# Second bias of a graph network's last layer: added to the kept rows by PoolE instead of through a three-row product on PE

## The chip, the cores and the metric

One Trainium2 chip, one core of it. The metric is the device time of one execution in microseconds (us). The engines are named as in the profile: PE (TensorE, with its weight loads as PEld), DVE (VectorE), ACT (ScalarE), POOL (GpSimd, PoolE) and SP (SyncE, which here only issues DMAs). A name with q at its end (SPq, POOLq) is the sequencer of that engine.

## What is computed

A graph of 50,000 nodes with 128 features each and 12,500 edges. Two graph attention layers, a sum with the input and a layer norm give x1. Then a message layer and a two-layer network give the result. The part that the change touches is the last one:

```python
def _L1_gnn_ref(x, edge_attr, W1, b1, W2, b2, eps, edge_index):
    ...
    agg = jax.ops.segment_sum(msg, dst, num_segments=x.shape[0])
    h = (1.0 + eps) * x + agg
    return jax.nn.relu(h @ W1 + b1) @ W2 + b2
...
x = _layernorm(x + _L1_gnn_ref(x, edge_attr_128, ...), axis=-1)
```

W1 is 128 x 256, W2 is 256 x 128, all float32. b2 holds 128 numbers, one for each feature. The x that enters here is x1, and it is used twice: in h, and in the sum ahead of the last layer norm.

## The kernel before

The program is written out by hand for each engine, with semaphores between them. It has four stages in order of time: the edges are sorted and the first attention layer's tables are made (up to about 300 us); attention layer 1; attention layer 2; the edges' messages are gathered, summed and added into agg_tab in DRAM (up to about 1740 us); and the network over all nodes (1740 to 2190 us), which is the stage of this case.

The network takes the 50,000 rows in CHUNKS = 98 chunks of 500 rows. A chunk is a tile of P = 125 partitions with U = 4 rows of D = 128 numbers each (the profile writes such a tile as 128x512). The function each_chunk runs an engine's step `network(n, k, e)` for n = 0 to 97: the first 8 and the last ones written out, the rest in a loop with 8 steps in its body; k is n modulo 8. The engines run the steps shifted against each other:

- SP loads x1's rows into bx (load_bx; eight slots, four in ax and four in ae) and agg's rows into ba (load_ba) six chunks ahead, and stores finished rows (put_out).
- DVE, step n: `hin_of(n + 3)` makes h = (1 + eps) * x1 + agg (L1278, two operands in SBUF); `y_bias_of(n - 1)` makes the layer norm's shift out of moment and rstd (L1283, 4 numbers a partition, two operands in SBUF); `result_sum(n)` adds PE's result in PSUM to the same rows bx (L1290), and takes statistics (L1294, L1299).
- PE, step n: `hidden(n + 1)`, two float32 products with 512 columns (L1537); `turn_hin(n + 2)`, four float32 transposes (L1530); `output(n)`, the second layer: a product that puts b2 into the bank pb[7] (L1542), then eight float32 products with 128 columns that add to it (L1545). A float32 product stands in the profile as two records, so L1545 has 16 a chunk and L1537 has 4.
- ACT, step n: two relus out of PSUM (L1811), the copy of the turned h (L1806), rstd (L1815, L1817), and the four scaled copies that make the output rows (L1823).
- POOL has no part in this stage; its last work is adding edge messages into agg_tab (L813).

pb[7] is a single bank: output(n) waits for y_sum, which result_sum(n - 1) raises, and result_sum(n) waits for y_psum, which output(n) raises.

b2 is float32, and the product at L1542 is bf16. So DVE splits b2 once, at 278 us, into three bf16 rows whose sum is b2 to float32's precision (L984 to L990, `part_step`), and ones16 (3 x 125 ones) is the other operand:

```python
te.matmul(pb[7][0:P, :], ones16[:], b2_parts[:].unsqueeze(1).broadcast_to([3, U, D]), start=True, stop=False)
```

Every later product of the bank then adds (start=False). Earlier in the program POOL has one elementwise operation of a similar size: `split_run` at L658, a subtraction of two operands in SBUF, 98 partitions by 512, 25 times.

Of the kernel before, what the change touches and what calls it, by code (L numbers as in the profile page):

```python
# [7 lines left out]
BF16 = mybir.dt.bfloat16  # L8
# [6 lines left out]
def build_gnn(nc, x, src, dst, edge_attr, W1g, a1g, W2g, a2g, W1m, b1m, W2m, b2m, epsm, out):  # L15
    N, D = x.shape
    E = src.shape[0]
    P = 128
    ROWS = 125
    T = E // ROWS  # L20
    U = 4
# [24 lines left out]
    with ctx:  # L46
        def sb(name, shape, dt=F32):
            return ctx.enter_context(nc.sbuf_tensor(name, shape, dt))

        def bank(name, shape, dt=F32):  # L50
            return ctx.enter_context(nc.psum_tensor(name, shape, dt))

        def sem(name):
            return ctx.enter_context(nc.semaphore(name))
# [24 lines left out]
        ident = sb("ident", [128, 128])  # L79
# [9 lines left out]
        pick_first = sb("pick_first", [P, P])  # L89
        not_last = sb("not_last", [P, 1])  # L90
        ln_eps = sb("ln_eps", [128, 1])
        ones16 = sb("ones16", [3, P], BF16)
        pb = [bank(f"pb{k}", [128, 512]) for k in range(8)]
        pool_step = sem("pool_step")
        pool_go = sem("pool_go")
# [88 lines left out]
        w1m = sb("w1m", [D, 2, 128])  # L184
        w2m = sb("w2m", [128, 2, D])
        b1 = sb("b1", [128, 2])
        b2 = sb("b2", [3, D])
        b2_rest = sb("b2_rest", [3, 3, D])
        b2_part = sb("b2_part", [3, 3, D], BF16)
        b2_parts = sb("b2_parts", [3, D], BF16)  # L190
        eps1 = sb("eps1", [128, 1])
        weights_loaded = sem("weights_loaded")
        weights_step = sem("weights_step")
        weights_ready = sem("weights_ready")
# [155 lines left out]
        bx = (ax, ae)  # L350
# [10 lines left out]
        post_bias = sb("post_bias", [P, 4, U])  # L361
        b_loaded = [sem(f"b_loaded_{k}") for k in range(8)]
        hin_ready = sem("hin_ready")
        hin_turned = sem("hin_turned")
        hin_t_ready = sem("hin_t_ready")
        hid_psum = sem("hid_psum")
# [63 lines left out]
        def each_chunk(engine, step):  # L430

            for n in range(8):
                step(n, n, 0)
            with engine.Fori(1, 1 + B_LOOPS) as eight:
                for k in range(8):
                    step(eight * 8 + k, k, eight)
            for n in range(8 + 8 * B_LOOPS, CHUNKS):
                step(n, n % 8, n // 8)

        def there(n, ahead_by):  # L440

            return not isinstance(n, int) or 0 <= n + ahead_by < CHUNKS
# [4 lines left out]
        def _(sp):  # L447
# [15 lines left out]
            sp.dma_start(w1m[:], W1m.rearrange("d (c f) -> d c f", c=2)).then_inc(weights_loaded, 16)  # L463
            sp.dma_start(w2m[:], W2m.rearrange("(c p) f -> p c f", p=128)).then_inc(weights_loaded, 16)
            sp.dma_start(b1[:], b1m.rearrange("(c p) -> p c", p=128), allow_slow_non_contiguous=True).then_inc(weights_loaded, 16)
            sp.dma_start(b2[:], b2m.partition_broadcast(3)).then_inc(weights_loaded, 16)
            sp.dma_start(eps1[:], epsm.partition_broadcast(128)).then_inc(weights_loaded, 16)
            for c, ends in enumerate((src, dst)):
                sp.dma_start(ekey_i[:, c, 0:U * E_WHOLE].rearrange("p (t u) -> p t u", u=U),
# [144 lines left out]
        def _(pool):  # L614
            gp = nc.gpsimd
# [25 lines left out]
                            pattern=[[0, P]], channel_multiplier=1)  # L641
            gp.affine_select(out=pick_first[:], in_=ones[0:P, 0:P], compare_op=ALU.is_equal, fill=0.0, base=0,
                            pattern=[[0, P]], channel_multiplier=1)
            gp.memset(ones16[:], 1.0)
            gp.memset(ln_eps[:], 1e-5)
            pool.wait_ge(zero_ready, 1)
            gp.affine_select(out=not_last[:], in_=zero[:, 0:1], compare_op=ALU.is_equal, fill=-4.0 * N, base=-(P - 1),
# [155 lines left out]
            def add_rows(turn, k, before_count):  # L803

                pool.wait_ge(last_ready, turn + 1)
                pool.sem_inc(pool_go, 1)
                pool.wait_ge(e_copied, turn + 1)
                pool.sem_inc(pool_go, 1)
                if before_count is not None:
                    pool.wait_ge(rows_out[1 - k], before_count * (16 * U) + put_before[2][1 - k])  # L810
                    pool.sem_inc(pool_go, 1)
                for j in range(U):
                    gp.indirect_dma_start(  # L813
                        out=agg_tab, out_offset=bass.IndirectOffsetOnAxis(ap=e_rows[:, k, j:j + 1], axis=0),
                        in_=e_sum[:, k, j], in_offset=None, compute_op=ALU.add).then_inc(rows_out[k], 16)
# [20 lines left out]
                edges(turn, turn % 2, turn // 2)  # L836
            add_rows(TURNS - 1, 0, TURNS // 2)

        @block.vector
        def _(dve):  # L840
            v = nc.vector
# [11 lines left out]
            for c in range(2):  # L853
                last = v.tensor_copy(pair_i[:, :, c], key_i[:, c])
# [12 lines left out]
            for h in range(2):  # L867
                last = v.tensor_tensor_scan(cum[:, h], ones[0:HH, 0:LO], deg[:, h], 0.0, ALU.mult, ALU.add)
# [8 lines left out]
            for h in range(2):  # L877
                last = v.tensor_scalar(cum[:, h], cum[:, h], base[:, h:h + 1], None, ALU.add)
# [91 lines left out]
            for k in range(2):  # L970
                v.tensor_tensor(wa_tmp[:, k], w1g[:], a1b[:, :, k * FH:(k + 1) * FH], ALU.mult)
                last = v.tensor_tensor(w2_tmp[:, k], w2g[:, :, 0:D],
                                       a2b[:, k * D:(k + 1) * D].unsqueeze(1).broadcast_to([128, C2, D]), ALU.mult)
            v.tensor_scalar(eps1[:], eps1[:], 1.0, None, ALU.add).then_inc(weights_step, 1)
            dve.wait_ge(weights_step, 1)
            for k in range(2):
                v.tensor_reduce(wa[:, k], wa_tmp[:, k], AX.X, ALU.add)
                last = v.tensor_reduce(w2g[:, :, D + k], w2_tmp[:, k], AX.X, ALU.add)

            def part_step(ins, n):  # L980
                ins.then_inc(weights_step, 1)
                dve.wait_ge(weights_step, n)

            part_step(v.tensor_copy(b2_part[:, 0], b2[:]), 2)  # L984
            part_step(v.tensor_tensor(b2_rest[:, 0], b2[:], b2_part[:, 0], ALU.subtract), 3)
            part_step(v.tensor_copy(b2_part[:, 1], b2_rest[:, 0]), 4)
            part_step(v.tensor_tensor(b2_rest[:, 1], b2_rest[:, 0], b2_part[:, 1], ALU.subtract), 5)
            part_step(v.tensor_scalar(b2_rest[:, 2], b2_part[:, 0], ident[0:3, 0:1], None, ALU.mult), 6)
            part_step(v.scalar_tensor_tensor(b2_rest[:, 2], b2_part[:, 1], ident[0:3, 1:2], b2_rest[:, 2], ALU.mult, ALU.add), 7)
            v.scalar_tensor_tensor(b2_parts[:], b2_rest[:, 1], ident[0:3, 2:3], b2_rest[:, 2], ALU.mult, ALU.add).then_inc(weights_ready, 1)  # L990


            dve.wait_ge(meta_loaded, 16)
# [291 lines left out]

            def result_sum(n, k):
                dve.wait_ge(y_psum, n + 1)
                if there(n, -4):
                    dve.wait_ge(y_out, n - 3)
                v.tensor_tensor(post_sum[:, k % 4].rearrange(flat), pb[7][0:P, :], bx[k // 4][:, k % 4].rearrange(flat),  # L1290
                                ALU.add).then_inc(y_sum, 1)
                dve.wait_ge(y_sum, n + 2)
                for j in range(U):
                    last = v.bn_stats(post_stat[:, j], post_sum[:, k % 4, j])  # L1294
                last.then_inc(ln_stats, 1)
                dve.wait_ge(ln_stats, n + (CHUNKS + TURNS + 1))
                dve.sem_inc(dve_go, 1)
                for j in range(U):
                    last = v.bn_aggr(post_moment[:, k % 4, j], post_stat[:, j])  # L1299
                last.then_inc(ln_moments, 1)  # L1300
# [14 lines left out]
        def _(pe):  # L1315
            te = nc.tensor
# [6 lines left out]
            with pe.Fori(0, TURNS) as turn:  # L1323
                for j in range(U):
                    pe.wait_ge(count_hot_ready, turn * U + (j + 1))
                    for h in range(2):
                        last = te.matmul(pb[0][0:HH, h * LO:(h + 1) * LO], hot[:, 0, j, h * HH:(h + 1) * HH],
                                         hot[:, 0, j, HI:], start=False, stop=False)
# [150 lines left out]
            for o, pick in ((0, pick_last), (2, pick_first)):  # L1479
                te.matmul(pb[2][0:P, o * T:(o + 1) * T], pick[:], s2_all[:], start=True, stop=True)  # L1480
                last = te.matmul(pb[2][0:P, (o + 1) * T:(o + 2) * T], pick[:], key_pad[:, 1:T + 1], start=True, stop=True)
# [44 lines left out]
            def turn_hin(n, k):  # L1526
                pe.wait_ge(hin_ready, n + 1)
                pe.wait_ge(hin_t_ready, n + 1)
                for j in range(U):
                    last = te.transpose(pb[4][:, j * P:(j + 1) * P], hin[:, k % 2, j], ident[0:P, 0:P])  # L1530
                last.then_inc(hin_turned, 1)

            def hidden(n):
                pe.wait_ge(hin_t_ready, n + 2)
                for c in range(2):
                    pe.wait_ge(hid_ready, n * 2 + (c + 1))
                    te.matmul(pb[5 + c][:, 0:G], w1m[:, c], hin_t, start=True, stop=True).then_inc(hid_psum, 1)  # L1537

            def output(n, k):
                pe.wait_ge(y_sum, n + 1)  # L1540
                pe.wait_ge(hid_ready, n * 2 + 4)
                te.matmul(pb[7][0:P, :], ones16[:], b2_parts[:].unsqueeze(1).broadcast_to([3, U, D]), start=True, stop=False)  # L1542
                for j in range(U):
                    for c in range(2):
                        last = te.matmul(pb[7][0:P, j * D:(j + 1) * D], hid[:, k % 2, c, j * P:(j + 1) * P], w2m[:, c],  # L1545
                                         start=False, stop=(j == U - 1 and c == 1))
                last.then_inc(y_psum, 1)

            def network(n, k, e):
                if there(n, 1):  # L1550
                    hidden(n + 1)
                if there(n, 2):
                    turn_hin(n + 2, k + 2)
                output(n, k)
# [312 lines left out]
```

## Time and profile before

| what | us |
|---|---|
| median of 3 runs | 2193.19 (2192.64 to 2193.57) |
| the profiled execution, its own time | 2192.56 |
| its span, first to last instruction | 2190.8 |
| network stage in it, from the first transpose of L1530 to the end | 1740.2 to 2190.8 |

The profiled execution lies 0.6 us under the median; 1.8 us of its time lie outside the span. In the profile a timeline row gives the start, the duration (of a merged row: from its first start to its last end), engine, line and operation, out<-in by tile names, and in brackets how long the engine was idle before it and what ended that. Tile names come without buffer numbers: `b_parts` is b2_parts, `agg` as an output of L1278 is hin, `ar<-pb,ax` at L1290 is post_sum. The granted clock of TensorE is a share of 2.4 GHz.

### The profile page before, as it was taken

To read this page: it belongs to the slowest core of one execution; us is meant where nothing else is said; L and a number is where in the kernel's file an instruction comes from. 1 tells how busy PE (TensorE), PEld (TensorE's weight loads), DVE (VectorE), ACT (ScalarE), POOL (GpSimd) and SP (SyncE) were. 2 spreads that over 40 slices of the span, in tenths; PEclk is the share of its full clock that TensorE was granted. 3 is DMA by queue.
4 is the path that set the end of the run, shared out by engine and by line. 5 is a ranking of instruction groups with operands and counts; after the bars stand their busy time and mean duration, and the time that the engine had idled before them with its cause. 6 is when DMAs were issued, how large, how long until landed. Compare 5 with 4: busy or idle time off the path is not lost.

```text
span 2190.8 us, 35353 instructions
## 1 busy us (share of the span) xinstructions
PE 1492.1 (68%) x8270; PEld 1084.3 (49%) x8270; DVE 1433.7 (65%) x4945; ACT 1108.9 (51%) x2948; POOL 1025.3 (47%) x979
## 2 busy tenths in 40 slices
PE   7566558888888888944445423443333499999998
PEld 3454435555556555633333323343333366666665
DVE  8999967777777777645454546555555366666665
ACT  0788736566666665623333311111111188888887
POOL 2566664554455555146666567777777400000000
PEclk9777769999999999965555555657666699999999
DMA  4578723333333333111111113333333455555553
GB/s 114 223 291 311 290 86 96 109 97 95 95 104 105 101 102 102 56 32 41 40 40 41 35 52 59 59 58 58 59 59 59 100 169 173 176 180 175 173 180 107
DMA packets 134581, 246.61 MB, mean 113 GB/s; under 512 B 33626, under 2 KB 47583, under 8 KB 131596
## 3 DMA queue, kind: packets, MB, share of 16 engines
q1 hardware_dynamic: 94540, 195.11, 25.8%
q0 software_dynamic: 40000, 51.04, 11.7%
q8 instruction: 15, 0.25, 0.0%
q14 instruction: 26, 0.21, 0.0%
HBM read 118.09 MB, written 123.17 MB: 110 GB/s over the span
## 4 chain that ended last, share of the span: by engine, by line
PE 43%; DVE 19%; issue 16%; POOL 9%; ACT 8%; DMA 2%; DVEq 1%; POOLq 0%; ACTq 0%; SPq 0%
PE pb L1545 9%; PE pb L1537 8%; POOL xs_room L799 5%; POOL agg_tab L813 4%; PE pb L1493 4%; PE pb L1405 4%; PE pb L1431 3%; PE pb L1416 3%; PE pb L1518 3%; PE pb L1417 3%; DVE a_stat L912 2%; PE pb L1494 2%; PE pb L1530 2%; ACT ar L1601 2%; DVE ar L905 2%
## 5 line engine op out<-in xcount | busy, mean ns | idle before, releaser
L701 POOL DMA_INDIRECT xin<-in_x_dram,slots_a x200 | 225.7, 1128 | 263.3 <-issue 238.3
L1518 PE MATMUL pb<-msg,same 128*128 128x128 f32 x800 | 152.6, 378 | 283.2 <-DVE msg L1255 252.0
L1518 PEld LDWEIGHTS pb<-msg,same 128*128 128x128 f32 x800 | 148.1, 290 | 287.4 <-issue 287.4
L799 POOL DMA_INDIRECT xs_room<-x_tab,slots_d x200 | 195.8, 979 | 63.0 <-issue 60.9
L1545 PE MATMUL pb<-w2m,hid_room 128*128 128x128 f32 x1568 | 201.1, 282 | 0.0
L1545 PEld LDWEIGHTS pb<-w2m,hid_room 128*128 128x128 f32 x1568 | 182.4, 192 | 22.2 <-issue 22.2
L1537 PE MATMUL pb<-agg,w1m 128*128 128x512 f32 x392 | 186.4, 598 | 1.5 <-ACT agg L1806 1.5
L813 POOL DMA_INDIRECT agg_tab<-xs_room,e_rows x100 | 157.6, 1576 | 39.0 <-issue 29.9
L1794 ACT COPY xs_room<-pb 128x512 f32<-128x512 f32 x25 | 14.6, 585 | 309.8 <-PE pb L1518 297.1
L1811 ACT ACTIVATE hid_room<-pb,b 128x512 f32<-128x512 f32 x196 | 134.7, 687 | 68.1 <-PE pb L1537 68.1
L1431 PE MATMUL pb<-w2g,xx_t 128*128 128x130 f32 x800 | 116.2, 288 | 72.0 <-issue 61.7
L1601 ACT ACTIVATE ar<-ar,a_bias,a_rstd 128x128 f32<-128x128 f32 x392 | 160.7, 482 | 0.2 <-DVE a_bias L924 0.2
L1823 ACT ACTIVATE xin<-ar,post_bias,post_rstd 128x128 f32<-128x128 f32 x392 | 160.1, 479 | 0.0
L1431 PEld LDWEIGHTS pb<-w2g,xx_t 128*128 128x128 f32 x800 | 98.4, 192 | 97.5 <-issue 92.9
L758 POOL DMA_INDIRECT x_tab<-x1s,slots_c x100 | 103.7, 1037 | 86.4 <-issue 71.3
L711 POOL DMA_INDIRECT g_tab<-g2s,slots_c x100 | 99.9, 999 | 84.4 <-ACT g2s L1680 52.9
L670 POOL DMA_INDIRECT meta_tab<-row_stage,move_idx x100 | 101.4, 1014 | 80.6 <-DVE move_idx L957 57.7
L1417 PE MATMUL pb<-agg,carry 128*128 128x512 f32 (+1 forms) x400 | 136.7, 424 | 0.0
L1405 PE MATMUL pb<-w1g,xt 128*128 128x512 f32 x200 | 116.0, 665 | 0.0
L748 POOL DMA_INDIRECT g<-g_tab,slots_b x100 | 96.6, 966 | 40.4 <-issue 34.1
L1416 PE MATMUL pb<-msg,same 128*128 128x512 f32 x200 | 109.8, 632 | 5.2 <-ACT agg L1665 5.1
L1493 PE MATMUL pb<-msg,same 128*128 128x129 f32 x104 | 41.4, 501 | 89.7 <-DVE msg L1148 63.3
(238 smaller groups left out, 3720.9 us busy)
## 6 DMA issues: line engine op xcount, KB each, us to landing
g_tab<-same SPq DMA_DIRECT2D x23, 1105.0 KB, 4.3
agg_tab<-same SPq DMA_DIRECT2D x29, 872.0 KB, 6.2
ax<-in_x_dram SPq DMA_DIRECT2D x98, 256.0 KB, 2.7
x_tab<-ar SPq DMA_DIRECT2D x98, 256.0 KB, 2.1
ar<-agg_tab SPq DMA_DIRECT2D x98, 256.0 KB, 2.9
out_dram<-xin SPq DMA_DIRECT2D x98, 256.0 KB, 2.2
ax<-x_tab SPq DMA_DIRECT2D x50, 256.0 KB, 2.7
ae<-x_tab SPq DMA_DIRECT2D x48, 256.0 KB, 2.7
```

What stands on the lines that cost most here:

```text
L701: gp.indirect_dma_start(out=rows[:, k, j], out_offset=None, in_=x, in_offset=bass.IndirectOffsetOnAxis(ap=slots_a[:, k, j, c:c + 1], axis= ...
L799: gp.indirect_dma_start(out=rows[:, k, j], out_offset=None, in_=x1_tab, in_offset=bass.IndirectOffsetOnAxis(ap=slots_d[:, k, j, c:c + 1], ...
L813: gp.indirect_dma_start(out=agg_tab, out_offset=bass.IndirectOffsetOnAxis(ap=e_rows[:, k, j:j + 1], axis=0), in_=e_sum[:, k, j], in_offset ...
L1405: te.matmul(pb[4 + j % 2][0:P, :], xt[:, 1, j * P:(j + 1) * P], w1g[:].rearrange("d h f -> d (h f)"), start=True, stop=True).then_inc(h_ps ...
L1416: te.matmul(o, same[:, j], m, start=True, stop=False)
L1417: last = te.matmul(o, carry[:, j], b, start=False, stop=True)
L1431: last = te.matmul(pb[3][0:P, 0:D + 2], xx_t[:, c], w2g[:, c], start=(c == 0), stop=(c == C2 - 1))
L1518: last = te.matmul(pb[k][0:P, j * D:(j + 1) * D], same4[:, k, i, j * P:(j + 1) * P], msg2[:, i, 0:D], start=(i == 0), stop=(i == U - 1))
L1537: te.matmul(pb[5 + c][:, 0:G], w1m[:, c], hin_t, start=True, stop=True).then_inc(hid_psum, 1)
L1545: last = te.matmul(pb[7][0:P, j * D:(j + 1) * D], hid[:, k % 2, c, j * P:(j + 1) * P], w2m[:, c], start=False, stop=(j == U - 1 and c == 1))
L1601: last = a.activation(ar[:, w, i, j], ar[:, w, i, j], ACT.Identity, bias=a_bias[:, w, i, j:j + 1], scale=a_rstd[:, w, i, j:j + 1])
L1823: last = a.activation(outb[:, k, j], post_sum[:, k, j], ACT.Identity, bias=post_bias[:, k, j:j + 1], scale=post_rstd[:, k, j:j + 1])
```

## The change

b2 is loaded as a row for each of the 125 partitions. A step on POOL adds it to the rows x1 in place, after h was made from them (it waits for hin_ready) and ahead of result_sum, which waits for x1b_ready. The product of the three rows, its operands and their preparation on DVE go, and the first product of each slice of pb[7] starts the sum.

```diff
-        ones16 = sb("ones16", [3, P], BF16)
...
-        b2 = sb("b2", [3, D])
-        b2_rest = sb("b2_rest", [3, 3, D])
-        b2_part = sb("b2_part", [3, 3, D], BF16)
-        b2_parts = sb("b2_parts", [3, D], BF16)
+        b2 = sb("b2", [P, D])
...
-            sp.dma_start(b2[:], b2m.partition_broadcast(3)).then_inc(weights_loaded, 16)
+            sp.dma_start(b2[:], b2m.partition_broadcast(P)).then_inc(weights_loaded, 16)
...
-            gp.memset(ones16[:], 1.0)
...
+            def network(n, k, e):
+                pool.wait_ge(hin_ready, n + 1)
+                gp.tensor_tensor(bx[k // 4][:, k % 4], bx[k // 4][:, k % 4], b2[:].unsqueeze(1).broadcast_to([P, U, D]),
+                                 ALU.add).then_inc(x1b_ready, 1)
+
+            each_chunk(pool, network)
...
-            part_step(v.tensor_copy(b2_part[:, 0], b2[:]), 2)
...
-            v.scalar_tensor_tensor(b2_parts[:], b2_rest[:, 1], ident[0:3, 2:3], b2_rest[:, 2], ALU.mult, ALU.add).then_inc(weights_ready, 1)
+            last.then_inc(weights_ready, 1)
...
             def result_sum(n, k):
                 dve.wait_ge(y_psum, n + 1)
+                dve.wait_ge(x1b_ready, n + 1)
...
-                te.matmul(pb[7][0:P, :], ones16[:], b2_parts[:].unsqueeze(1).broadcast_to([3, U, D]), start=True, stop=False)
                 for j in range(U):
                     for c in range(2):
                         last = te.matmul(pb[7][0:P, j * D:(j + 1) * D], hid[:, k % 2, c, j * P:(j + 1) * P], w2m[:, c],
-                                         start=False, stop=(j == U - 1 and c == 1))
+                                         start=(c == 0), stop=(c == 1))
```

On PE, in the body of the network's loop, one step of the kernel before and then one of the changed kernel (a row with x8 is eight products in a row; its line numbers are 5 or 6 lower in the changed kernel, since lines above went):

```order
L1536 ISA [waits hin_t_ready]
L1537 MATMUL pb<-agg,w1m 128x512 [waits hid_ready]
L1536 REGISTER_ALU
L1537 MATMUL pb<-agg,w1m 128x512 [waits hid_ready]
L1530 MATMUL pb<-ident,agg 128x128 [waits hin_t_ready,hin_ready]
L1530 MATMUL pb<-ident,agg 128x128 x3
L1541 REGISTER_ALU [waits y_sum]
L1542 MATMUL pb<-b_parts,ones 128x512 [waits hid_ready]
L1545 MATMUL pb<-w2m,hid_room 128x128 x8
```

```order
L1531 ISA [waits hin_t_ready]
L1532 MATMUL pb<-agg,w1m 128x512 [waits hid_ready]
L1531 REGISTER_ALU
L1532 MATMUL pb<-agg,w1m 128x512 [waits hid_ready]
L1525 MATMUL pb<-ident,agg 128x128 [waits hin_t_ready,hin_ready]
L1525 MATMUL pb<-ident,agg 128x128 x3
L1536 REGISTER_ALU [waits y_sum]
L1539 MATMUL pb<-w2m,hid_room 128x128 [waits hid_ready]
L1539 MATMUL pb<-w2m,hid_room 128x128 x7
```

The last transpose is now followed by the first product of the second layer, and the waits of the bias product moved to it. On DVE, one step of the loop body of the changed kernel:

```order
L1271 ISA [waits b_loaded_3]
L1272 SCALAR_TENSOR_TENSOR agg<-ax,eps,ar 128x512 [waits hin_turned]
L1276 REGISTER_ALU
L1277 SCALAR_TENSOR_TENSOR post_bias<-post_moment,post_rstd 128x4 [waits ln_rstd_ready]
L1281 REGISTER_ALU
L1284 REGISTER_ALU [waits x1b_ready,y_psum]
L1285 TENSOR_TENSOR ar<-pb,ax 128x512 [waits y_out]
L1289 BN_STATS post_stat<-ar 128x6 [waits y_sum]
L1289 BN_STATS post_stat<-ar 128x6 x3
```

Its order is that of before; only the wait for x1b_ready is new. On POOL, the end of the changed kernel's program around its loop (before, the program ended with the rows of L813):

```order
L809 DMA agg_tab<-xs_room,e_rows 50576x128 [waits last_ready,e_copied,rows_out_1]
L809 DMA agg_tab<-xs_room,e_rows 50576x128 x3
L838 TENSOR_TENSOR ax<-ax,b 128x512 [waits hin_ready] x4
L838 TENSOR_TENSOR ae<-ae,b 128x512 [waits hin_ready] x4
L431 UNCONDITIONAL_BRANCH
L431 ISA
L838 TENSOR_TENSOR ax<-ax,b 128x512 [waits hin_ready]
L837 REGISTER_ALU
```

POOL gets one addition a chunk, which stands behind its last message DMAs.

## Rows read from the trace of the kernel before

**Rows 1.** Busy times in a stretch of the stage: stretch, us, PE, PEld, DVE, ACT, POOL, clock, DMA, GB/s:

```profile
1750.00:2150.00 400.00, 400.00 (x2248) 274.43 (x2247) 247.34 (x986) 337.32 (x800) 0.00 (x0) 1.00 0.52 175
```

**Rows 2.** The chain that ended last, one chunk of it: start us, us, what:

```profile
1905.25 0.32 PE pb L1542
1905.57 1.98 PE pb L1545 x16
1907.55 1.72 PE pb L1537 x4
1909.27 0.44 PE pb L1530 x4
```

**Rows 3.** Timeline of ACT over one chunk:

```profile
1903.99 0.69 ACT L1811 ACTIVATE hid_room<-pb,b 128x512 f32<-128x512 f32 x1 [0.46 <-PE pb L1537]
1904.85 0.69 ACT L1811 ACTIVATE hid_room<-pb,b 128x512 f32<-128x512 f32 x1 [0.17 <-PE pb L1537]
...
1906.35 1.63 ACT L1823 ACTIVATE xin<-ar,post_bias,post_rstd 128x128 f32<-128x128 f32 x4
```

**Rows 4.** Timeline of DVE over the same chunk:

```profile
1903.22 0.69 DVE L1290 TENSOR_TENSOR ar<-pb,ax 128x512 f32<-128x512 f32 x1 [1.03 <-PE pb L1545]
...
1905.27 0.72 DVE L1278 SCALAR_TENSOR_TENSOR agg<-ae,eps,ar 128x512 f32<-128x512 f32 x1
1906.48 0.16 DVE L1283 SCALAR_TENSOR_TENSOR post_bias<-post_moment,post_rstd 128x4 f32<-128x4 f32 x1 [0.50 <-ACT post_rstd L1817]
1907.59 0.69 DVE L1290 TENSOR_TENSOR ar<-pb,ax 128x512 f32<-128x512 f32 x1 [0.94 <-PE pb L1545]
```

**Rows 5.** Timeline of PE over the same chunk:

```profile
1904.65 0.60 PE L1530 MATMUL pb<-ident,agg 128*128 128x128 f32 x4
1905.18 0.39 PE L1542 MATMUL pb<-b_parts,ones 3*128 3x512 bf16 x1
1905.50 2.05 PE L1545 MATMUL pb<-w2m,hid_room 128*128 128x128 f32 x16
1907.39 0.59 PE L1537 MATMUL pb<-agg,w1m 128*128 128x512 f32 x1
```

**Rows 6.** Timeline of PE in attention layer 1, transposes and a float32 product behind them:

```profile
388.16 0.60 PE L1392 MATMUL pb<-ident,xin 128*128 128x128 f32 x4
388.59 1.02 PE L1416 MATMUL pb<-msg,same 128*128 128x512 f32 x2
```

**Rows 7.** L1545's records of one chunk, ns min/median/max:

```profile
L1545 PE MATMUL pb<-w2m,hid_room x16: 274/275/377, 1905.5 to 1907.3; 128*128 128x128 f32 x16
```

**Rows 8.** All of POOL's L658 and of DVE's L949, ns min/median/max:

```profile
L658 POOL TENSOR_TENSOR xs_room<-xs_room x25: 1160/1167/1612, 60.2 to 262.7; 98x512 bf16<-98x512 f32 x25
...
L949 DVE TENSOR_TENSOR pos_i<-found x25: 163/586/1308, 68.6 to 270.9; 128x4 int32<-128x4 f32 x25
```

**Rows 9.** Timeline of the sorting stage, two places with an L658:

```profile
64.03 0.62 ACT L1608 CAST xs_room<-xs_room 98x512 bf16<-98x512 f32 x1 [1.42 <-DVE xs_room L937]
...
64.73 1.61 POOL L658 TENSOR_TENSOR xs_room<-xs_room 98x512 bf16<-98x512 f32 x1 [2.98 <-ACT xs_room L1608]
...
93.35 0.74 DVE L890 SCALAR_TENSOR_TENSOR xs_room<-pb,key,before 128x512 bf16<-128x512 f32 x1
...
93.88 1.17 POOL L658 TENSOR_TENSOR xs_room<-xs_room 98x512 bf16<-98x512 f32 x1
...
94.48 0.60 DVE L949 TENSOR_TENSOR pos_i<-found 128x4 int32<-128x4 f32 x1
```

**Rows 10.** Timeline of DVE, the last split of b2 and what follows:

```profile
280.01 0.34 DVE L990 SCALAR_TENSOR_TENSOR b_parts<-b_rest,ident 3x128 bf16<-3x128 f32 x1
282.37 0.27 DVE L999 TENSOR_SCALAR meta_i<-meta_in 128x200 int32<-128x200 int32 x1 [2.01 <-DMA meta_in<-meta_tab]
```

**Rows 11.** Timeline of SP at the program's start, the loads of a2 (128 KB) and b2:

```profile
5.76 0.90 SPq L462 DMA_DIRECT2D a2b<-in_L_gnn_a_dram  x1
...
9.08 0.34 SPq L466 DMA_DIRECT2D b<-in_L_gnn_b_dram  x1
```

More of the change, by code:

```diff
@@ L363, in build_gnn @@
         hin_ready = sem("hin_ready")
+        x1b_ready = sem("x1b_ready")
         hin_turned = sem("hin_turned")
@@ L978, in _ @@
                 last = v.tensor_reduce(w2g[:, :, D + k], w2_tmp[:, k], AX.X, ALU.add)
-            def part_step(ins, n):
-                ins.then_inc(weights_step, 1)
-                dve.wait_ge(weights_step, n)
-            part_step(v.tensor_copy(b2_part[:, 0], b2[:]), 2)
[L985 to L989, printed above, removed]
-            v.scalar_tensor_tensor(b2_parts[:], b2_rest[:, 1], ident[0:3, 2:3], b2_rest[:, 2], ALU.mult, ALU.add).then_inc(weights_ready, 1)
+            last.then_inc(weights_ready, 1)
             dve.wait_ge(meta_loaded, 16)
```

## The prediction

> **What bounds the kernel now.** I read the busy times by stretch first. Over 400 us of the network stage PE is busy for all 400, at the full clock of 2.4 GHz (share 1.00), while DVE is busy for 247, ACT for 337 and POOL for none [rows 1]. Then the chain of waits: in this stage it runs through PE alone, and a chunk of it is 0.32 + 1.98 + 1.72 + 0.44 = 4.46 us [rows 2]. The chunks repeat alike, 98 times. Then the timelines of the three engines over one chunk, for what PE's neighbours have left when PE gets faster. ACT idles 0.46 + 0.17 us a chunk for PE's L1537 [rows 3], and DVE idles 0.94 us for L1545 and 0.50 us for ACT [rows 4]. So every piece taken off PE shortens the chunk, until a ring through ACT or DVE takes over.
>
> **What goes on PE.** The bias product starts at 1905.18 and L1545 at 1905.50, which makes 0.32 us [rows 5]. But more than that goes with it, since its two borders cost time as well.
> - Ahead of it: the four transposes of L1530 start at 1904.65 and the product 0.53 us later [rows 5]. In attention layer 1, where a float32 record of 512 columns lasts the same 0.59 us as here, four transposes of the same shape are followed by such a product after 0.43 us [rows 5, 6]. The float32 successor costs 0.10 us less, and it too has semaphores ahead of it.
> - Behind it: the first record of L1545 lasts 377 ns, the median 275 [rows 7]. The extra 0.10 us is the first weight load, which lies bare. With a float32 predecessor I expect it hidden: in layer 1 the two records behind the transposes take 1.02 us together, which is 0.43 and 0.59, with no bare load in the first [rows 5, 6].
>
> So the chunk loses 0.32 + 0.10 + 0.10 = 0.52 us. The same from the parts that stay: L1537 1.72 [rows 2], transposes 0.43 [rows 6], L1545 from 1905.50 to 1907.39 less 0.10, so 1.79 [rows 5, 7]; sum 3.94, against 4.46. Each is made of differences of rounded rows, good to 0.02; I take 0.51. That is 98 x 0.51 = 50 us. The lower end is that both borders stay and only the piece of the chain goes: 98 x 0.32 = 31 us.
>
> A rule of the Trainium skill prices it lower. TensorE: Matmul & The Clock Gate, section "Back-to-back issue gap", gives a bf16 product of N columns N/2.4 + 2.5 ns, which is 216 ns for 512. By that alone the sum would be 21 us, an estimate from that page. The rows have the product's start and its follower's 0.32 us apart, so the trace does not agree that the columns are all of it.
>
> **What ACT has left.** ACT must do, from the start of the second relu to the end of the output copies, 1904.85 to 1907.98, which is 3.13 us, and ahead of it one relu of 0.69 us: 3.82 us a chunk [rows 3]. That is 0.12 below 3.94. The ring holds PE's pace, though its idle time nearly vanishes. Had I to add ACT's present wait of 0.17 for the second relu, it would come to 3.99; but that wait shrinks when the first relu comes late, so I leave it out.
>
> **What POOL adds.** One addition of 512 float32 numbers a partition, both operands in SBUF. The nearest row is L658: 1167 ns, 1612 at the longest [rows 8]. The partitions (125 for 98) lie side by side, so I take 1.17 us. Its ends: 0.72 us, DVE's time for L1278, the same kind of work [rows 4], and 1.61 us. POOL has no other work in the stage [rows 1] and may use 3.94 us a chunk. It runs when hin_ready comes, three chunks ahead of result_sum, so x1b_ready is always there in time, and the new wait costs DVE next to nothing.
>
> **What it does to DVE.** This is the part that could spoil the gain. L949 is four numbers a partition and lasts 163 ns when alone; beside an L658 it lasts up to 1308 [rows 8]. At 94.48 it ends at 95.08, and L658 at 95.05 [rows 9]: DVE stood until POOL was done. L890, with one large operand in PSUM and one in SBUF, runs 0.21 us into L658 and is over before it [rows 9], so it was not caught. In the changed stage POOL starts 0.08 us (ACT's cast ends at 64.65, L658 starts at 64.73 [rows 9]) after L1278 ends, which is at 1905.99, and runs until 1907.24. L1283 would start at 1906.48 [rows 4] and has two operands in SBUF: it is caught and ends at 1907.27, not 1906.64. The next L1290 starts when PE is done; in the shorter chunk that is 0.51 us earlier than 1907.59, at 1907.08. So L1290 comes about 0.2 us late. It has one operand in PSUM, as L890, and is not caught itself.
> - What is late next: y_sum, for which PE's next output waits. L1290 starts 0.20 us after L1537 starts and lasts 0.69 [rows 4, 5]; output starts 1.72 + 0.43 = 2.15 us after it. That leaves 1.2 us.
> - Does the lateness pile up? Each chunk adds 0.1 to 0.2 us, and POOL moves with it, since it starts off L1278. L1283 does not move: it hangs on ACT's rstd. After three or four chunks L1278 ends past 0.45 us late, L1283 is ready when POOL starts and goes ahead, and L1290 is back in time. The lateness swings between 0 and about 0.6 us, under the 1.2. Cost: 0.
>
> The Trainium skill has this as a rule against the change: SBUF — State Buffer, section "Who interferes with whom", says that a DVE instruction with two SBUF inputs and a GpSimd instruction that reads SBUF exclude each other for the whole instruction. By that rule, the trace agrees: L949 shows it with its 1308 ns.
>
> **Edits with no price.** DVE's seven splits of b2 end at 280.35, and DVE then idles 2.01 us for the load of meta_in [rows 10]: they are hidden, and their going gives 0; were that load in time, 2.3 us. The memset of ones16 goes too, one short POOL instruction in the setup: 0. b2's load grows from 1.5 to 62.5 KB; the 128 KB of a2 take SP 0.90 us to issue and b2 0.34 [rows 11], so at most 0.56 us, on a queue that runs far ahead of the sorting loop: 0. The traffic of the stage stays 768 KB a chunk; its rate rises by 4.45/3.94 and the DMA share from 0.52 to about 0.59 [rows 1].
>
> **Sum.** The profiled execution's own 2192.6 less 50 is 2142.6. It stands 0.6 us under the median of 2193.2, and the median less 50 is 2143.
>
> **Rivals.**
> - *Only the piece goes.* The borders stay, because it is the waits in front of L1545 or the change from transposes to products that makes them. For it: at the present borders something costs 0.10 each, and the trace of this stage has no transpose followed by L1545. Against it: layer 1's 0.43 us. 98 x 0.32 = 31 us, 2162; with the columns alone, half of a 512-column float32 record (1.72/4/2 = 0.215 us), 21 us, 2172. Chance 0.10. (The columns alone are what the page TensorE: Matmul & The Clock Gate of the Trainium skill counts.)
> - *DVE and POOL become a ring.* POOL catches L1283 each time, so that L1290 to the end of L1278 (2.77 us), 0.08, POOL's 1.17 and 0.06 for L1283 and the start of L1290 follow each other: 4.08 us a chunk, 0.37 less than now, 36 us, 2157. It needs L1283 to lose also when both are ready, for instance because ACT's rstd comes late with the statistics. Chance 0.07.
> - *Slower.* The same ring with a dearer addition. It decides from the price where the ring passes 4.46 + 0.05 us, which is an addition of 1.60 us. With L658's longest, 1.61, it is 4.52 us a chunk, 0.06 more than now: 2199. It needs both the long addition and the lost race every time; the median of L658's 25 is 1.17. Chance 0.02.
> - *It does nothing.* ACT's ring could stop it early (3.99 us if nothing gives), and that still gains 45 us, 2148, which lies inside my range. For no change at all the chunk would have to stay at 4.46, against PE's idle-free row. Chance 0.01.
>
> **How the numbers follow.** My forecast has a chance of 0.80. Its own range is 2140 to 2149: the sum's rounding below, ACT's ring above. To leave no more than 2 in 10 out with the other cases the range goes up to the ring with POOL, 2157. A measurement of this kernel can tell about 0.2% (4.4 us) from no change. Faster by more than that: 0.80 + 0.10 + 0.07 = 0.97. Within it 0.01. Slower 0.02.
>
> **What would show it.** The row of the bias product is gone; the chunk of the chain is 3.94 us; the transposes are followed by the second layer's product after 0.43 us, and its longest record is no more than about 280 ns. POOL's addition lasts 1.17 us. L1283's counterpart swings between 0.16 and some 0.8 us or waits, and PE does not wait for y_sum. ACT idles under 0.2 us a chunk. I am wrong if PE idles in the stage (then the ring with POOL or ACT), if the first product's record keeps 377 ns (the borders), or if POOL's addition lasts over 1.6 us.

## The result and the profile after

| | us |
|---|---|
| before, median of 4 runs | 2193.38 (2192.64 to 2194.38) |
| changed, median of 4 runs | 2144.14 (2142.46 to 2147.46) |
| ratio, 95% interval | 0.9777 (0.9760 to 0.9794) |
| changed, the profiled execution and its span | 2147.46, 2145.7 |

The changed kernel is 49 us faster; 50 were forecast. One thing that stands ahead of the prediction has to be put right: a chunk has 512 rows on 128 partitions, not 500 on 125 (125 is the height of the sorting stage's key tiles), and b2 as a row for each is 64 KB. No number of the sum used it.

Busy times of the changed kernel in a stretch of the network stage (columns as in [rows 1]):

```profile
1760.00:2110.00 350.00, 350.00 (x2130) 260.59 (x2129) 294.08 (x979) 331.12 (x796) 111.86 (x89) 1.00 0.59 200
```

PE is still busy throughout, at the full clock. ACT has gone from 84% to 95%, DVE from 62% to 84%, of which a part is standing at POOL's lock, and POOL from nothing to 32%. The chain that ended last, one chunk of it (compare [rows 2]):

```profile
1904.05 1.79 PE pb L1539 x16
1905.84 1.72 PE pb L1532 x4
1907.56 0.44 PE pb L1525 x4
1907.99 1.79 PE pb L1539 x16
```

The sum is 3.95 us against 4.46; the piece of 0.32 is gone and the second layer has shrunk from 1.98 to 1.79. The timeline of PE for the same chunk shows where (compare [rows 5]):

```profile
1903.45 0.60 PE L1525 MATMUL pb<-ident,agg 128*128 128x128 f32 x4
1903.89 1.95 PE L1539 MATMUL pb<-w2m,hid_room 128*128 128x128 f32 x16
1905.67 0.59 PE L1532 MATMUL pb<-agg,w1m 128*128 128x512 f32 x1
```

From the first transpose to the second layer it is 0.44 us where 0.53 led to the bias product, and the second layer takes 1.78 where it took 1.89. Its records, all of POOL's additions (those on ax and those on ae) and all of DVE's shifts (ns min/median/max):

```profile
L1539 PE MATMUL pb<-w2m,hid_room x16: 275/275/276, 1903.9 to 1905.6; 128*128 128x128 f32 x16
...
L838 POOL TENSOR_TENSOR ax<-ax,b x50: 1257/1268/1711, 1742.8 to 2125.7; 128x512 f32<-128x512 f32 x50
L838 POOL TENSOR_TENSOR ae<-ae,b x48: 1264/1268/1290, 1758.9 to 2117.7; 128x512 f32<-128x512 f32 x48
...
L1277 DVE SCALAR_TENSOR_TENSOR post_bias<-post_moment,post_rstd x98: 156/884/1269, 1759.4 to 2139.7; 128x4 f32<-128x4 f32 x98
```

No record of 377 ns is left [rows 7]. The weight loads of the second layer, before and now, show why:

```profile
1905.50 1.86 PEld L1545 LDWEIGHTS pb<-w2m,hid_room 128*128 128x128 f32 x16 [0.23 <-issue]
```

```profile
1903.78 1.87 PEld L1539 LDWEIGHTS pb<-w2m,hid_room 128*128 128x128 f32 x16
```

Before, the first load began with the first product's own record, at 1905.50, so it lay bare. Now it begins at 1903.78, 0.11 us ahead of the record at 1903.89, while the last transpose runs.

The shift L1277, 0.16 us by itself, has a median of 0.88. Three chunks in a row, DVE's h, the shift and result_sum, and POOL's addition, from the timeline:

```profile
1900.54 0.75 DVE L1272 SCALAR_TENSOR_TENSOR agg<-ax,eps,ar 128x512 f32<-128x512 f32 x1
...
1901.34 0.16 DVE L1277 SCALAR_TENSOR_TENSOR post_bias<-post_moment,post_rstd 128x4 f32<-128x4 f32 x1
1901.37 1.27 POOL L838 TENSOR_TENSOR ax<-ax,b 128x512 f32<-128x512 f32 x1 [2.82 <-DVE agg L1272]
...
1901.93 0.69 DVE L1285 TENSOR_TENSOR ar<-pb,ae 128x512 f32<-128x512 f32 x1 [0.43 <-PE pb L1539]
...
1904.77 1.27 POOL L838 TENSOR_TENSOR ax<-ax,b 128x512 f32<-128x512 f32 x1 [2.13 <-DVE agg L1272]
...
1905.28 0.78 DVE L1277 SCALAR_TENSOR_TENSOR post_bias<-post_moment,post_rstd 128x4 f32<-128x4 f32 x1 [0.59 <-ACT post_rstd L1811]
...
1905.98 0.68 DVE L1285 TENSOR_TENSOR ar<-pb,ae 128x512 f32<-128x512 f32 x1
...
1908.82 1.27 POOL L838 TENSOR_TENSOR ax<-ax,b 128x512 f32<-128x512 f32 x1 [2.78 <-DVE agg L1272]
...
1909.22 0.89 DVE L1277 SCALAR_TENSOR_TENSOR post_bias<-post_moment,post_rstd 128x4 f32<-128x4 f32 x1 [0.48 <-ACT post_rstd L1811]
```

In the first chunk DVE is late, so that the shift is ready as h ends. It starts 0.03 us ahead of POOL, is not caught, and result_sum is in time (it waits 0.43 us for PE). In the second POOL is first, and the shift ends with it, at 1906.06 to POOL's 1906.04. Then result_sum follows at once, a little late; in the third a little more. That swing, 0.16, 0.78, 0.89 and at times on to 1.2 us, goes through the stage: the shift is caught in 73 of the 98 chunks. As long as PE's chunks follow each other, result_sum is never more than 0.60 us late, and PE waits for y_sum in none of them.

Where the last microseconds are: the stage's first h comes at 1741.93 us in this execution and at 1739.36 before, with the same work ahead of it. And the granted clock at the stage's start (windows of the kernel before, then of the changed one; the last three columns are granted clock, DMA share, GB/s):

```profile
1745.00:1750.00 5.00, 4.18 (x17) 2.04 (x16) 0.75 (x1) 2.90 (x5) 0.00 (x0) 0.95 0.36 131
```

```profile
1745.00:1750.00 5.00, 4.33 (x9) 1.75 (x8) 0.74 (x2) 1.96 (x3) 2.35 (x2) 0.50 0.48 160
1750.00:1755.00 5.00, 5.00 (x17) 2.82 (x18) 0.02 (x1) 1.89 (x3) 1.26 (x1) 0.61 0.31 105
```

Before, PE was back at 2.4 GHz in the second of its chunks; here it stayed at 1.2 GHz for one more, 5.31 us where that takes 3.24. Both come and go from run to run (below). The clock is worth 2.1 us (5.31 less 3.24). That the rest of the 5 us between the profiled execution and the fastest is a later first h is not shown, since the fastest was not profiled.

### The profile page after: what moved, and what is told of

The parts are those of the page before. It is cut to its first block, busy times and chain, and to the rows that moved or that the text cites. A ratio compares the mean times of both kernels' runs of the same rounds, so it can differ in the third digit from the quotient of the medians.

```text
span 2145.7 us, 35382 instructions
## 1 busy us (share of the span) xinstructions
PE 1449.9 (68%) x8172; PEld 1079.0 (50%) x8172; DVE 1484.4 (69%) x4938; ACT 1103.7 (51%) x2948; POOL 1150.1 (54%) x1076
## 4 chain that ended last, share of the span: by engine, by line
PE 43%; DVE 20%; issue 17%; POOL 8%; ACT 8%; DMA 2%; DVEq 1%; ACTq 0%; POOLq 0%; SPq 0%
PE pb L1539 8%; PE pb L1532 8%; POOL xs_room L795 4%; PE pb L1400 4%; PE pb L1488 4%; POOL agg_tab L809 4%; PE pb L1513 3%; PE pb L1426 3%; PE pb L1412 3%; PE pb L1411 3%; DVE a_stat L916 2%; PE pb L1489 2%; PE pb L1525 2%; ACT ar L1595 2%; DVE ar L909 2%
## 5 line engine op out<-in xcount | busy, mean ns | idle before, releaser
L1539 PE MATMUL pb<-w2m,hid_room 128*128 128x128 f32 x1568 | 191.2, 275 | 0.8 <-DVE ar L1285 0.8
L1532 PE MATMUL pb<-agg,w1m 128*128 128x512 f32 x392 | 188.2, 603 | 1.3 <-ACT agg L1800 1.3
L838 POOL TENSOR_TENSOR ax<-ax,b 128x512 f32<-128x512 f32 x50 | 64.2, 1286 | 134.6 <-DVE agg L1272 134.6
L838 POOL TENSOR_TENSOR ae<-ae,b 128x512 f32<-128x512 f32 x48 | 60.9, 1269 | 130.3 <-DVE agg L1272 130.3
```

## The experiments

Each ratio is that of the variant's time to the time of the kernel before, run beside it, with its 95% interval. Each chunk time is the distance of two chunks' first transposes in the profile, its median over the stage. "..." marks what is left out of an edit.

**What makes the borders of the bias product dear?** The prediction took both borders off because the rows of attention layer 1 show none, and named no cause that it had tested. Of the 0.51 us that went, the product's columns are 0.216 (half of a float32 record's 0.43); the other 0.295 are borders. The first kernel is the one before, with the product widened by zero rows:

```diff
-        ones16 = sb("ones16", [3, P], BF16)
+        ones16 = sb("ones16", [128, P], BF16)
...
-        b2_parts = sb("b2_parts", [3, D], BF16)
+        b2_parts = sb("b2_parts", [128, D], BF16)
...
+            gp.memset(b2_parts[:], 0.0)
...
-            v.scalar_tensor_tensor(b2_parts[:], b2_rest[:, 1], ident[0:3, 2:3], b2_rest[:, 2], ALU.mult, ALU.add).then_inc(weights_ready, 1)
+            v.scalar_tensor_tensor(b2_parts[0:3], b2_rest[:, 1], ident[0:3, 2:3], b2_rest[:, 2], ALU.mult, ALU.add).then_inc(weights_ready, 1)
...
-                te.matmul(pb[7][0:P, :], ones16[:], b2_parts[:].unsqueeze(1).broadcast_to([3, U, D]), start=True, stop=False)
+                te.matmul(pb[7][0:P, :], ones16[:], b2_parts[:].unsqueeze(1).broadcast_to([128, U, D]), start=True, stop=False)
```

> The kernel before with its bf16 bias product kept, but over 128 rows (ones times b2's three parts, 125 rows of zeros) in place of 3. It asks what makes the two borders of that product dear: 454 less 394 is 0.51 us a chunk, of which its columns are about 0.216 (half of a float32 record's 0.43 us for 512 columns) and the borders 0.295. Theory A, the few rows: the borders go, the chunk is 3.94 + 0.22 = 4.16 us, the time 2193.4 less 98 x 0.295 = 2164.5. Theory B, the change between bf16 and float32: nothing goes, chunk 4.45, time 2193. Theory C, any product ahead of L1545 with the waits on it: chunk 4.45 as well.

Measured: 0.9869 (0.9853 to 0.9886) of the kernel before, 2162.58 us, chunk 4.156 where it was 4.454. PE's timeline:

```profile
1904.04 0.60 PE L1531 MATMUL pb<-ident,agg 128*128 128x128 f32 x4
1904.47 0.38 PE L1543 MATMUL pb<-b_parts,ones 128*128 128x512 bf16 x1
1904.69 1.95 PE L1546 MATMUL pb<-w2m,hid_room 128*128 128x128 f32 x16
```

The same product, bf16 between float32, with forty times the rows, costs 0.22 us instead of 0.51: 0.43 after the transposes, 0.22 to the next. A change of type is not the cause. Next, the float32 product over three rows:

```diff
-                te.matmul(pb[7][0:P, :], ones16[:], b2_parts[:].unsqueeze(1).broadcast_to([3, U, D]), start=True, stop=False)
+                te.matmul(pb[7][0:P, :], pick_first[0:3, :], b2[:].unsqueeze(1).broadcast_to([3, U, D]), start=True, stop=False)
```

> The kernel before with the bias product in float32 over 3 rows (a column mask that picks one of them, times b2 in float32). Its columns take two records of 0.216. Theory A, few rows make the borders: chunk 3.94 + 0.43 + 0.295 = 4.67 us, time 2193.4 + 98 x 0.216 = 2214.6. Theory B, the change of type makes them: chunk 3.94 + 0.43 = 4.37, time 2185.6. Theory C, any product there: 2214.6.

Measured: 1.0333 (1.0315 to 1.0351), 2265.23 us, chunk 5.19. And over 128 rows (the changed kernel without POOL's step, with this product in front of L1545's again):

```diff
+                te.matmul(pb[7][0:P, :], pick_first[:], b2[:].unsqueeze(1).broadcast_to([P, U, D]), start=True, stop=False)
```

> The float32 bias product over 128 rows (one row of ones, the others zero, times b2 in each row). Theories A and B both say that no border is left: chunk 3.94 + 0.43 = 4.37 us, time 2143 + 98 x 0.43 = 2185.3. Theory C, that any product with the waits makes borders: 4.67 us, 2214.

Measured: 1.0163 (1.0146 to 1.0180), 2227.03 us, chunk 4.80. Both expectations had one price wrong: a float32 product of 512 columns is two records of 0.43 us, so 0.86, not 0.43. I had halved a record that is already half of the product. With 0.86 the 128 rows give 3.94 + 0.86 = 4.80, as measured, and no border. Three rows add 0.39 to that, the 0.295 and another 0.10 between the product's own two records. The timelines, three rows and 128 (x11, since the view ended before the rest of the 16 records):

```profile
1906.13 0.60 PE L1530 MATMUL pb<-ident,agg 128*128 128x128 f32 x4
1906.66 1.12 PE L1542 MATMUL pb<-b,pick_first 3*128 3x512 f32 x2
1907.71 1.49 PE L1545 MATMUL pb<-w2m,hid_room 128*128 128x128 f32 x11
```

```profile
1903.69 0.60 PE L1516 MATMUL pb<-ident,agg 128*128 128x128 f32 x4
1904.13 1.02 PE L1528 MATMUL pb<-b,pick_first 128*128 128x512 f32 x2
1904.99 1.95 PE L1531 MATMUL pb<-w2m,hid_room 128*128 128x128 f32 x16
```

So in both types three rows have the borders and 128 have none; waits in front of the product are there in all four kernels. The few rows are the cause, neither the type nor the waits. Then two row counts between, in bf16, edited as the first kernel with 64 and 98 for 128.

> As the product over 128 rows, which took 2162.6 us with 4.16 us a chunk, but over 64. Are the borders a matter of fewer rows than its neighbours have, or of very few? If any smaller group of rows makes them: chunk 4.45 us, 0.99 to 1.00 of the kernel before. If only a group as small as 3 rows does: 4.16 us, 0.987. Theory A as it stands (fewer rows than the neighbours) says 4.45.

Measured: 1.0001 (0.9992 to 1.0011), 2192.32 us, chunk 4.457: the full borders.

> The same over 98 rows. If the number itself counts, borders stay and the chunk is 4.45 us. If rows are handled in coarse groups so that 98 fill the same ones as 128, they go: 4.16 us, 0.987 of the kernel before. The sorting stage has float32-free products over 98 rows between others over 128, which speaks for neither, since waits lie between them; I lean to the second.

Measured: 0.9873 (0.9857 to 0.9889), 2164.39 us, chunk 4.160: none. Timelines of 64 and 98 rows:

```profile
1906.62 0.60 PE L1531 MATMUL pb<-ident,agg 128*128 128x128 f32 x4
1907.16 0.39 PE L1543 MATMUL pb<-b_parts,ones 64*128 64x512 bf16 x1
```

```profile
1906.25 0.60 PE L1531 MATMUL pb<-ident,agg 128*128 128x128 f32 x4
1906.69 0.38 PE L1543 MATMUL pb<-b_parts,ones 98*128 98x512 bf16 x1
```

That the product has fewer rows than its neighbours is not enough, since 98 among 128 is free; somewhere between 64 and 98 the borders go. The weight loads go with them. Over 3 and 64 rows the load of the bias product and the first one of the second layer each begin within 0.01 us of their own product's record. Over 98 and 128 rows, in bf16, they begin 0.11 and 0.22 us ahead of it. The Trainium skill, TensorE: Matmul & The Clock Gate, section "Terms", has masks that select 32-row strips of the array: 98 rows reach into all four, 64 into two. The two runs fit that; that the line lies at 96 was not tried, and a line just above 64 rows would fit them as well.

**Does POOL's addition cost anything?** The changed kernel without it and without the wait for x1b_ready; b2 is left out of the result:

```diff
-            each_chunk(pool, network)
...
-                dve.wait_ge(x1b_ready, n + 1)
```

> The changed kernel without POOL's addition and without the wait for it; b2 is left out of the result. If POOL's addition is fully hidden, the time is that of the changed kernel, 2144 within 3, the chunk 3.94 us, and the shift of the layer norm lasts 0.16 us each time. If POOL's lock on DVE costs something after all, it is faster: up to 98 x 0.13 = 13 us if the lateness of 0.1 us a chunk reached PE.

Measured: 0.9783 (0.9767 to 0.9800), 2143.48 us, chunk 3.943, and the mean shift is 163 ns. No cost of the addition shows: the chunk is 3.943 with and without it. The changed kernel once more, next to three variants:

> The changed kernel once more, beside the next three on one chip. Expected 0.978 of the kernel before, as in its first runs, with the chunk at 3.94 us in the profile. What varies from run to run should lie ahead of the network stage (its first row came at 1737.7 to 1741.9 us in four profiles so far) and in whether PE's clock rises after the first or the second chunk, 2.1 us.

Measured: 0.9770 (0.9757 to 0.9784), 2142.43 us, chunk 3.942. In this profile the first h came at 1741.95 and the second interval of the stage was 3.24 us, the clock being back after the first chunk. Then the lock taken away, by letting POOL wait for the shift:

```diff
                 pool.wait_ge(hin_ready, n + 1)
+                if there(n, -4):
+                    pool.wait_ge(ln_bias_ready, n + (3 * TURNS - 3))
+                    pool.sem_inc(pool_go, 1)
```

> The changed kernel, but POOL's addition also waits for ln_bias_ready, so that it starts behind the shift of the same DVE step and never beside it. Theory of the prediction: the shift lasts 0.16 us in every chunk, where it was 0.8 to 1.2 in four of five, and the time is the same within 2 us, since DVE's lateness never reached PE. Rival: the lateness costs PE something that the profile does not show as a wait; then up to 5 us faster.

Measured: 0.9767 (0.9754 to 0.9781), 2142.06 us. The shift falls from a mean of 766 ns (median 884) to one of 163, and the time stays. From the groups of instructions by line:

```profile
L1280 DVE SCALAR_TENSOR_TENSOR post_bias<-post_moment,post_rstd 128x4 f32<-128x4 f32 x89 | 14.5, 163 | 43.9 <-ACT post_rstd L1814 42.8
```

So DVE's standing at the lock was never on the path. And the addition put on DVE, behind h, with POOL idle:

```diff
-            each_chunk(pool, network)
...
+                dve.wait_ge(hin_ready, n + 1)
+                v.tensor_tensor(bx[k // 4][:, k % 4], bx[k // 4][:, k % 4], b2[:].unsqueeze(1).broadcast_to([P, U, D]),
+                                ALU.add).then_inc(x1b_ready, 1)
```

> The changed kernel with the addition on DVE, right behind the one that makes h, and none on POOL. DVE's work of a chunk grows by about 0.7 us, from some 2.8 to 3.5, under PE's 3.94. Theory: what counts is that the product left PE, not where the addition went; the chunk stays 3.94 us and the time within 3 us. Rival: DVE has become so full that result_sum comes late; then y_sum makes PE wait, and the chunk is 4.0 to 4.2 us, 6 to 25 us slower.

Measured: 0.9777 (0.9764 to 0.9790), 2143.31 us, chunk 3.942. POOL is not needed for the gain; DVE had room, too.

**Where would it cost?** POOL's addition replaced by a longer one on unused rows, b2 left out of the result. POOL here also waits for its own addition of the chunk before, which had ended by then. First 1024 numbers a partition:

```diff
-                gp.tensor_tensor(bx[k // 4][:, k % 4], bx[k // 4][:, k % 4], b2[:].unsqueeze(1).broadcast_to([P, U, D]),
+                if there(n, -1):
+                    pool.wait_ge(x1b_ready, n)
+                gp.tensor_tensor(xs_all[:, 10240:11264], xs_all[:, 8192:9216], xs_all[:, 9216:10240],
                                  ALU.add).then_inc(x1b_ready, 1)
```

> The changed kernel with POOL's addition replaced by one of 1024 numbers a partition on unused rows, at the same place and with the same signal; b2 is left out of the result. The addition of 512 lasts 1.27 us, so this one about 2.45. Where does POOL's lock on DVE begin to reach PE? Theory of the prediction: a caught shift now makes result_sum 1.3 us late in one step, y_sum comes 0.20 + 1.3 + 0.69 = 2.2 us after PE's L1532 where PE needs it at 2.15; then POOL starts late, the shift goes first and the lateness is gone. So PE waits 0.1 to 0.3 us in every second or third chunk: 3 to 15 us over the changed kernel's 2143, up to 2158. Rival, the ring of the prediction: the shift is caught every time, and 2.77 + 0.08 + 2.45 + 0.06 = 5.36 us a chunk give 2143 + 98 x 1.42 = 2282.

Measured: 0.9852 (0.9836 to 0.9869), 2160.06 us; the addition 2.36 us. The expected alternation came: chunks of 3.94 and 4.18 us by turns, and 4.6 now and then, 17 us in all, 2 above the upper end. In the chunks of 4.6 PE waits up to 0.46 us for result_sum. The caught shift and what follows, on DVE:

```profile
1904.97 1.89 DVE L1279 SCALAR_TENSOR_TENSOR post_bias<-post_moment,post_rstd 128x4 f32<-128x4 f32 x1 [0.57 <-ACT post_rstd L1813]
1906.79 0.68 DVE L1287 TENSOR_TENSOR ar<-pb,ae 128x512 f32<-128x512 f32 x1
```

Then 1536 numbers, edited alike:

> The same with 1536 numbers a partition, about 3.65 us, still under PE's chunk of 3.94. Theory: a caught shift makes result_sum 2.5 us late, PE waits about 1.2 us for y_sum in every second chunk, 98 / 2 x 1.2 = 60 us over 2143, so 2200, slower than the kernel before; POOL alone would need 3.73 a chunk and is not the bound. Rival, the ring: 2.77 + 0.08 + 3.65 + 0.06 = 6.56 us a chunk, 2400. Rival, no effect below 3.94: 2143.

Measured: 0.9837 (0.9821 to 0.9854), 2155.78 us; the addition 3.45 us, chunk 4.08. This is not what I expected, which was 2200: the longer addition costs 13 us, no more than the shorter one, and in the profiles less (a mean chunk of 4.08 against 4.12). DVE's and then POOL's timeline:

```profile
1905.73 2.05 DVE L1274 SCALAR_TENSOR_TENSOR agg<-ax,eps,ar 128x512 f32<-128x512 f32 x1
1907.70 0.15 DVE L1279 SCALAR_TENSOR_TENSOR post_bias<-post_moment,post_rstd 128x4 f32<-128x4 f32 x1
1907.78 0.68 DVE L1287 TENSOR_TENSOR ar<-pb,ae 128x512 f32<-128x512 f32 x1
```

```profile
1903.78 3.45 POOL L840 TENSOR_TENSOR xs_room<-xs_room 128x1536 f32<-128x1536 f32 x1 [0.63 <-DVE agg L1274]
1907.86 3.44 POOL L840 TENSOR_TENSOR xs_room<-xs_room 128x1536 f32<-128x1536 f32 x1 [0.63 <-DVE agg L1274]
```

Now it is h (L1274) that the lock catches, 2.05 us for 0.72, until 1907.78, POOL being done at 1907.23. The shift's operands are there by then and it goes through at once, and POOL starts beside its end. PE stands at its transposes, whose first weight load waits for h, 0.39 us in this chunk:

```profile
1907.83 0.64 PEld L1527 LDWEIGHTS pb<-ident,agg 128*128 128x128 f32 x4 [0.39 <-DVE agg L1274]
```

It is a ring of the addition, 3.45, and 0.63 for the rest of h and the signal: 4.08 us, steady. With 1024 the lock hit the shift instead, for which result_sum and with it PE waits.

**Could the start of the stage be had cheaper?** PE idles 14.4 us ahead of it, and its granted clock falls to 0.50 meanwhile. The changed kernel with filler products in that gap:

```diff
+            for i in range(56):
+                te.matmul(pb[7][0:P, 0:448], ident16[:, 0:P], hot[:, i % 2, 0, 0:448], start=True, stop=True)
             turn_hin(0, 0)
```

> The changed kernel with 56 bf16 products of 448 columns put on PE ahead of the network stage, where PE idles some 14 us; their results go to pb[7] and are overwritten. If they hold the clock at 2.4 GHz until the stage begins, its first three chunks lose the 3.0 us that they have over 3.94 in the profile (5.37 + 5.31 + 4.17 less 3 x 3.94), and the time is 2 to 3 us under the changed kernel. If the clock is still at 1.2 GHz through them, they last 56 x 0.37 = 21 us and delay the stage by up to 7 us.

Measured: 0.9771 (0.9757 to 0.9784), 2142.54 us, beside 2142.43 for the changed kernel on the same chip: nothing to be told apart, and the 2 to 3 us expected did not come. The filler ran at the full clock, but ended at 1738.5, and PE idled 3.22 us until the first transpose. Three stretches:

```profile
1735.00:1740.00 5.00, 3.55 (x19) 1.64 (x17) 0.00 (x0) 0.00 (x0) 1.55 (x1) 1.00 0.40 43
1740.00:1745.00 5.00, 2.56 (x7) 1.30 (x8) 2.37 (x3) 0.58 (x1) 3.20 (x2) 0.84 0.87 286
1745.00:1750.00 5.00, 4.29 (x13) 1.92 (x13) 0.75 (x1) 2.59 (x5) 2.66 (x3) 0.82 0.50 158
```

The clock fell once more inside the stage, so the filler did not hold it. In the profile the first interval is 4.70 us where it was 5.35, and the second 3.28, the 3.24 that the changed kernel has where its clock comes back early. Other profiles (the changed kernel's second, and the variants with the lock removed or the addition on DVE) had that early return without any filler. From the stage's first transpose to the end it is 400.1 us with the filler, 400.7 in the changed kernel's second profile, with the early return, and 403.0 in its first, without. So the filler is worth 0.6 us at most against an early return, too little for these medians to tell.

## Why the prediction was right, and where it was off

- **What bounds it.** PE alone in the stage, before and after: borne out by the chain, and by the three placings of the addition, on POOL, on DVE or nowhere, that give the same chunk.
- **The sum on PE.** 0.32 + 0.10 + 0.10, with 3.94 us a chunk forecast and 3.943 measured; the two borders went as the rows of attention layer 1 said. Its reason was wrong, though. It put the gain on the float32 successor and predecessor, and its rival put the borders on the waits or on the change from transposes to products. The float32 product over three rows keeps the borders, and the bf16 product over 128 rows has none behind the same waits and transposes. The layer 1 rows were the right model because their product has 128 rows, which the prediction did not look at.
- **The columns alone.** With 98 or 128 rows the product costs 0.21 to 0.22 us (chunk 4.16 against 3.94), so with such a product the change would have gained 21 us. That is the 216 ns for 512 columns that the Trainium skill gives, TensorE: Matmul & The Clock Gate, section "Back-to-back issue gap". With 3 or 64 rows it costs 0.51 us, and the trace does not agree with that figure.
- **ACT.** It did not bind, but its account was off twice. ACT over one chunk of the changed kernel (compare [rows 3]):

```profile
1903.65 0.69 ACT L1805 ACTIVATE hid_room<-pb,b 128x512 f32<-128x512 f32 x1 [0.17 <-PE pb L1532]
...
1905.15 1.64 ACT L1817 ACTIVATE xin<-ar,post_bias,post_rstd 128x128 f32<-128x128 f32 x4
1906.73 0.69 ACT L1805 ACTIVATE hid_room<-pb,b 128x512 f32<-128x512 f32 x1
```

  The wait of 0.17 us for the second relu was left out because it would shrink. It is still 0.17. And the 3.82 us is too much: the next relu starts at 1906.73, 0.06 before the output copies end at 1906.79. From one second relu to the next first one it is 3.08, not 3.13, and 3.08 + 0.69 + 0.17 = 3.94. So ACT's own work is 3.77 us; leaving out the wait gave the right answer by luck. ACT waits for L1532 16.6 us in 350, 0.19 a chunk, and idles 0.21 in all, where under 0.2 was said.
- **POOL's price.** Off: 1.27 us, not 1.17, within the bounds of 0.72 and 1.61 except for the stage's first two, 1.70 and 1.71. Nothing hung on it.
- **The lock.** The shift was caught and the lateness swung between 0 and 0.60 us, as the prediction worked it out; its 0.1 to 0.2 us a chunk is 0.1, and it is gone after two to five chunks. No wait reached PE. The ring of the two rivals does not form at 1.27 us; at 2.36 the alternation costs 17 us, and the ring found at 3.45 goes through h, where the prediction had put it through the shift.
- **The slower rival's point,** an addition of 1.60 us, does not hold: with additions of 2.36 and 3.45 us the kernel is still 1.5% and 1.6% faster than before, since the ring through the shift that it rests on does not form.
- **Edits at nothing.** The splits' time on DVE turned into idle: before L993, DVE waits 4.09 us for meta_in where it waited 2.01 [rows 10]. b2's load takes SP 0.47 us to issue for 0.34 [rows 11], and the DMA share of the stage is 0.59, as forecast.
- **The last microsecond.** 2143.0 forecast, 2144.14 and 2142.43 measured in two sets. The first h of the stage came between 1736.3 and 1742.1 us in the profiles of all variants, with the same work ahead of it, and the moment at which the clock comes back moves 2.1 us. The sum treated all 98 chunks alike and had no term for either; why they vary was not settled.

## What to carry to other kernels

- A small side product in a dense stream on PE is not priced by its columns alone: look at the distance to its neighbours on both sides, and compare it with the distance that the neighbours have among themselves elsewhere in the trace. If its rows are few, zero rows up to the neighbours' height may be a gain by a few lines: here 1.3%, without another engine.
- Before an operation goes to an engine that locks another, ask which instruction it will catch, and how long that one's result may be late. Here the shift stood 0.6 to 1.1 us in 73 of 98 chunks and it cost nothing, since what hangs on it had a margin of 1.2 us and was never over 0.60 late.
- A lateness that feeds back into the start of its cause may limit itself, as with the addition of 1.27 us, or settle into a ring, as with 3.45; follow it over several steps, not over one.

## What the runs showed of the hardware

- A product over 3 or 64 rows between products over 128 costs about 0.1 us ahead of it and 0.2 behind it, the bare weight load of its follower included (0.53 for 0.43, 0.32 for 0.22, and 377 ns for 275); one over 98 rows costs no border. In float32 over 3 rows, the product's own second half is 0.10 us late as well. Why the weight loads do not begin earlier there, no run shows.
- A DVE instruction with two operands in SBUF stands until POOL's elementwise instruction with two operands in SBUF is done, whether it has 4 numbers a partition (0.16 us by itself, 1.89 and at most 2.31 with POOL's 2.36) or 512 (0.72 by itself, 2.05 with POOL's 3.45). One with an operand in PSUM did not: L1285 keeps its 0.69 us beside POOL, in the chunk at 1901.93.
- POOL's addition of float32 takes 1.27, 2.36 and 3.45 us for 512, 1024 and 1536 numbers a partition: 1.09 us for each 512 more.
